# Graph attention over windows of 64 nodes instead of blocks of 128, with queries from a ring in SBUF

## The chip, the cores and the metric

The kernel runs on one core of one Trainium2 chip. The metric is the device time of one execution in microseconds. The kernel before takes 3601.92 us, the median of 3 runs (3598.97 to 3603.53). The core has a matrix engine (PE, its weight loads shown apart as PEld), three engines for elementwise work (DVE, ACT, POOL), and SP, which here only issues transfers. POOL also issues the gathers, which fetch rows of DRAM by a list of indices.

## The reference

Two graph layers run over x with 6250 nodes of 512 features and 106250 edges (src, dst, weight), sorted by dst. All values are 32-bit floats.

```
h  = relu(layernorm(x))
xg = h @ W_gcn                                  # 128 wide
s[d] = sum over edges (src -> d) of weight * xg[src]
x1 = x + (s + b_gcn) @ W_fc.T + b_fc
h1 = relu(layernorm(x1))
Q, K, V = h1 @ Wq, h1 @ Wk, h1 @ Wv             # 8 heads of 64
w_e  = exp(clip(K[src] . Q[dst] / 8, -5, 5))    # one per edge and head
a[d] = sum_e V[src] * w_e / (sum_e w_e + 1e-6)
t = h1 + a
out = x1 + (t - mean(t)) * rsqrt(var(t) + 1e-5) * gamma + beta   # mean, var over the nodes
```

## The kernel before

Every engine has its own instruction stream, written out by hand; the streams meet at semaphores. `run_steps` (line 26) writes each stream as a software pipeline: the body is repeated 4 times (`RING`) or 12 times (`LONG`) in a loop, and `Item(turn, place, by, count)` says which slot a part of the body works on, `by` slots ahead of or behind the current one.

Nodes are grouped in 49 blocks of 128 (`NB`), edges in 416 chunks of 256 (`NC`). A slot is a chunk with a block that it has edges of; there are NS = 416 + 48 = 464 slots, and both layers use the same ones. A slot has two tiles of 128 edges. Tables made at the start (lines 876 to 926) hold for every slot and edge the source row, the destination's number within the block, and the weight, and for every slot its block and whether the slot before has the same block (`same_block`). They are made by comparing slot numbers with counts on DVE and multiplying with the matching columns on PE.

The stages follow one another: tables and first projection (`step0`), then first-layer edges (`edges0`), attention (`step2`), and finishing. In `edges0` POOL gathers two tiles of xg (line 613), DVE makes weighted 0/1 matrices (line 1016), PE multiplies (line 1205), DVE adds into a running block sum (line 1009). When a block ends its x1, h1, Q, K and V are computed. K and V are stored to DRAM as rows of 1024 values (line 520); Q stays in SBUF, in the tensor `att`, which holds 50 strips of 520 columns. Strip b holds the Q of block b − 1 at first and the sums of block b later (512 for V·w, 8 for the weights).

In `step2`, which the change rewrites, one slot does this:

- POOL clips the scores of slot n (line 638), issues two gathers of K and V rows for slot n + 3 (line 625), and multiplies V by the weights for all 8 heads of tile 0 (line 649).
- ACT takes the exponential (line 781), multiplies the 8 heads of tile 1 one by one (line 756), copies the turned 0/1 matrices out of PSUM (line 766) and the gather's indices (line 775).
- DVE multiplies K with the queries of both tiles (line 1044), sums over each head (line 1047), makes two 0/1 matrices edge by node for slot n + 2 (line 1057), and adds the sums of slot n − 2 into `att` (line 1067).
- PE turns 0/1 matrices (line 1234), sums messages by node (line 1244: two halves of 260 columns, both tiles added up in PSUM), and spreads the queries of the block over the edges (line 1254). A 32-bit matmul shows as two instructions.

PE and DVE read the slot's block number from SBUF in each slot (line 468). A gather may overwrite a place of the ring of 4 once both message halves of the slot there are done.

```
ahead.wait(pool, message1_ready, back=RING)
ahead.wait(pool, message0_ready, back=RING)
gather_kv(ahead, 0)
gather_kv(ahead, 1)
...
nc.gpsimd.tensor_tensor(*message_of(it, 0), ALU.mult).then_inc(message0_ready, 1)
```

Finishing divides by the weight sums, adds h1, sums over all nodes with a matrix of ones on PE, subtracts the mean, sums squares likewise, and scales, adds beta and x1 and stores.

Of the kernel before, what the change touches and what calls it, by code (L numbers as in the profile page):

```python
# [13 lines left out]
P = 128  # L14
CHUNK = 2 * P
RING = 4
LONG = 12
f32, i32 = mybir.dt.float32, mybir.dt.int32
# [7 lines left out]
def run_steps(engine, count, ahead, behind, step, ring=RING):  # L26
# [5 lines left out]
    first = -(-(behind + ring) // ring)  # L32
# [15 lines left out]
class Item:  # L48
# [12 lines left out]

    def wait_ring(self, engine, sems, per, back=0):

        if not self.fixed or self.turn - back >= 0:
            engine.wait_ge(sems[self.r], (self.turn + (1 - back)) * per)


def build_program(nc, x, src, dst, edge_weight, W_gcn, b_gcn, W_fc, b_fc, Wq, Wk, Wv, gamma, beta, out):
# [7 lines left out]
    TAIL = N - (NB - 1) * P  # L76
    NC = -(-E // CHUNK)
    NG = -(-NC // P)
    NS = NC + NB - 1
    MODULUS = 1 << NB.bit_length()  # L80
# [4 lines left out]
    HALF = AW // 2  # L85
    COLUMNS = 8
    NONE = NB * P
    assert (NONE + 1) * CHUNK < 1 << 24 and NG * P * CHUNK < 1 << 24
    assert HID == P and NS <= 512 and D == 512

    ctx = ExitStack()
    with ctx:
# [11 lines left out]
        kv_dram = dram("kv_rows", (NB * P, 2 * D))  # L104
        x1_dram = dram("x1_rows", (NB * P, D))
# [8 lines left out]
        att = sb("att", [P, (NB + 1) * AW])  # L114
        rows_of = sb("rows_of", [P, NS, 2], i32)
        dst_in_block = sb("dst_in_block", [P, NS, 2])
        weight_of = sb("weight_of", [P, NS, 2])
        row_number = sb("row_number", [P, 1])
        out_of_order = sb("out_of_order", [1, 1], i32)
        same_block = sb("same_block", [P, NS])  # L120
        block_of = sb("block_of", [1, NS], i32)


        finished = sb("finished", [1, NS], i32)


        group_ends = sb("group_ends", [1, NS], i32)
# [3 lines left out]
        gather_rows = sb("gather_rows", [P, LONG, 2], i32)  # L131
# [8 lines left out]
        ARENA = 2 * RING * 2 * D + RING * 2 * P + 2 * 2 * P + RING * 2 * AW + 2 * 2 * D + 2 * 2 * HEADS  # L140
        ARENA = max(ARENA + GROUP * P, KT * 3 * D + 8 * D + (4 * LONG + GROUP + 1) * P)
# [32 lines left out]
        xg_in = c.take(LONG, 2, HID)  # L174
        onehot_w = c.take(LONG, 2, P)
# [6 lines left out]
        kv_out = c.take(2 * D)  # L182

        c = Carver()
        kv_in = c.take(RING, 2, 2 * D)
        onehot = c.take(RING, 2, P)
# [4 lines left out]
        score = c.take(2, 2, HEADS)  # L191

# [5 lines left out]
        mean_b = c.take(D)  # L198
        scale_b = c.take(D)
        gamma_b = c.take(D)  # L200
        beta_b = c.take(D)


        class TableCarver(Carver):
            def take(self, *shape, dt=f32):
                n = 1
                for s in shape:
                    n *= s
                v = att[:, self.at:self.at + n]
                self.at += n  # L210
                if dt != f32:
                    v = v.bitcast(dt)
                if len(shape) == 2:
                    v = v.rearrange("p (a b) -> p a b", a=shape[0])
                return v
# [7 lines left out]
        slot_no = c.take(NS)  # L223
        chunk_of = c.take(NS)
        block_f = c.take(NS)
        block_base = c.take(NS)
        chunk_no = c.take(NG)
        chunk_end = c.take(NG)
        block_start = c.take(NB - 1)
        passed = c.take(NG, NB - 1)  # L230
        blocks_passed = c.take(NG)
        later = c.take(NG, NS)
        selects = c.take(NG, NS)
        partition_no = c.take(1)
        next_raw = c.take(NG, CHUNK, dt=i32)
        falls = c.take(NG, CHUNK)
        fall_count = c.take(1)

# [5 lines left out]
        edge_in_chunk = c.take(1, CHUNK)  # L244
        row_raw = c.take(CHUNK, dt=i32)
        row_key = c.take(CHUNK)
        at = c.at
        compared = c.take(COLUMNS, CHUNK)
        end_rows = TableCarver(at).take(3, NS)
        assert 3 * NS <= COLUMNS * CHUNK  # L250
# [3 lines left out]
        assert c.at <= (NB + 1) * AW  # L254
# [26 lines left out]
        tables_ready = sem("tables_ready")  # L281
# [138 lines left out]
        def slot_scalar(table, it):  # L420
            return table[:, it.n:it.n + 1] if it.fixed else table[:, bass.ds(it.n, 1)]
# [885 lines left out]
```

## Time and profile before

| | |
|---|---|
| median of 3 runs | 3601.92 us |
| profiled execution, its span | 3595.2 us |
| tables, first projection | 0 to 157.8 us |
| first-layer edges | 157.8 to 1362.3 us (first product at 164.6) |
| last K, Q, V | 1362.3 to 1395.6 us |
| attention, first product to last add | 1395.6 to 3349.5 us |
| finishing | 3349.5 to 3595.2 us |
| busy share of the span | PE 84%, DVE 77%, POOL 69%, ACT 43% |

For the profiled execution only its span is listed: from its first instruction to its last. The runs' times are for other executions, and their median lies 6.7 us above that span. A row of a timeline gives the start, the busy time, the engine, the line of the program, the operation, the output and inputs with their shapes, the number of instructions in the group, and in brackets the idle time before it and what ended it. "PEclk" is the granted clock of the matrix engine as a share of full speed, "DMA" the mean busy share of the 16 transfer engines. "issue" stands for idle time in which the engine waited for nothing that the profile shows.

### The profile page before, as it was taken

The page shows a single profiled execution, that of the slowest core. Times are in us where ns is not written, and L with a number is a line of the kernel's source. Part 1 is how long each engine was busy: PE and PEld are TensorE (multiplying, and loading weights), DVE is VectorE, ACT ScalarE, POOL GpSimd, SP SyncE. Part 2 cuts the span into 40 slices and gives each one's busy share as a digit, 9 for nine tenths or more (in the row PEclk, how much of TensorE's full clock was granted, in tenths as well). Part 3 has the DMA queues.
Part 4 walks back from the last instruction along what each step waited for, and adds up shares of the span by engine and source line. Part 5 has one row for each costly group of instructions (what it writes and reads, how often), then busy time and mean ns, then how long its engine had stood idle before and what let it go on. Part 6 is the DMA issues. An engine that isn't in the chain of part 4 may idle for free. (4 is left out here: it accounts for less than half of the span.)

```text
span 3595.2 us, 63602 instructions
## 1 busy us (share of the span) xinstructions
PE 3018.2 (84%) x10668; PEld 1813.3 (50%) x10669; DVE 2782.8 (77%) x4677; ACT 1554.8 (43%) x6063; POOL 2476.8 (69%) x2871
## 2 busy tenths in 40 slices
PE   5768878888878888999999999999999999999650
PEld 3644444444444444555555555555555555555220
DVE  5644444444444445999999999999999999999989
ACT  2511211211111213666666666666666666666130
POOL 0177777777777773777777777777777777777435
PEclk9878989888889899999999999999999999999985
DMA  4433333333333335777777777777777777777526
GB/s 127 129 90 109 112 101 108 111 102 105 109 101 106 111 102 164 253 252 247 251 247 252 252 247 250 248 252 252 246 251 247 252 252 247 250 247 253 180 82 207
DMA packets 231903, 674.36 MB, mean 188 GB/s; under 512 B 37058, under 2 KB 46014, under 8 KB 231676
## 3 DMA queue, kind: packets, MB, share of 16 engines
q0 software_dynamic: 163328, 547.48, 48.5%
q1 hardware_dynamic: 68348, 124.87, 10.5%
q14 instruction: 208, 1.70, 0.2%
q8 instruction: 19, 0.31, 0.0%
HBM read 604.80 MB, written 67.39 MB: 187 GB/s over the span
## 5 line engine op out<-in xcount | busy, mean ns | idle before, releaser
L625 POOL DMA_INDIRECT arena<-kv_rows,gather_rows x928 | 902.5, 973 | 505.3 <-issue 444.3
L613 POOL DMA_INDIRECT arena<-xg_rows,gather_rows x928 | 887.7, 957 | 451.6 <-issue 223.7
L1244 PE MATMUL bank<-arena 128*128 128x260 f32 x3712 | 927.7, 393 | 115.6 <-DVE att L1067 93.9
L756 ACT ACTIVATE arena<-arena 128x64 f32<-128x64 f32 x3712 | 982.0, 337 | 15.0
L1254 PE MATMUL bank<-att,arena 128*128 x1856 | 875.7, 594 | 2.6 <-ACT arena L766 2.6
L1244 PEld LDWEIGHTS bank<-arena 128*128 128x128 f32 x3712 | 667.1, 189 | 297.5 <-issue 162.1
L1009 DVE SCALAR_TENSOR_TENSOR arena<-arena,same_block,bank 128x128 f32<-128x128 f32 x464 | 159.8, 344 | 571.8 <-PE bank L1205 407.4
L1047 DVE TENSOR_REDUCE arena<-arena 128x16 f32<-128x1024 f32 x464 | 565.9, 1220 | 16.1
L1044 DVE TENSOR_TENSOR arena<-arena,bank 128x1024 f32<-128x1024 f32 x464 | 560.0, 1207 | 19.2 <-PE bank L1254 11.3
L1057 DVE TENSOR_SCALAR arena<-column,dst_in_block 128x128 f32<-128x128 f32 x928 | 551.8, 634 | 9.5 <-PE bank L1244 6.7
L1193 PE MATMUL bank<-arena 128*128 128x512 f32 x1176 | 543.0, 620 | 13.2 <-DVE arena L1002 6.4
L649 POOL TENSOR_TENSOR arena<-arena 128x512 f32<-128x512 f32 x464 | 495.4, 1068 | 12.6 <-ACT arena L781 1.0
L1205 PE MATMUL bank<-arena 128*128 128x128 f32 x1856 | 349.9, 330 | 182.9 <-DVE arena L1009 121.0
L1254 PEld LDWEIGHTS bank<-att,arena 128*128 128x128 f32 x1856 | 351.6, 190 | 257.0 <-issue 231.0
L1205 PEld LDWEIGHTS bank<-arena 128*128 128x128 f32 x1856 | 289.8, 226 | 264.0 <-issue 202.6
L781 ACT ACTIVATE arena<-arena 128x16 f32<-128x16 f32 x464 | 107.6, 232 | 721.7 <-POOL arena L638 721.7
L1193 PEld LDWEIGHTS bank<-arena 128*128 128x128 f32 x1176 | 230.3, 199 | 333.0 <-issue 274.9
L1067 DVE SCALAR_TENSOR_TENSOR att<-att,same_block,bank 128x520 f32 x464 | 344.9, 743 | 4.6 <-PE bank L1244 4.6
L1016 DVE TENSOR_SCALAR arena<-column,dst_in_block,weight_of 128x128 f32<-128x128 f32 x928 | 289.5, 361 | 0.1
L1234 PEld LDWEIGHTS bank<-ident,arena 128*128 128x128 f32 x928 | 111.4, 140 | 277.1 <-DVE arena L1057 198.3
L732 ACT ACTIVATE arena<-arena,b_gcn_col 128x128 f32<-128x128 f32 x49 | 19.7, 402 | 488.1 <-DVE arena L1009 484.8
L727 ACT ACTIVATE gather_rows<-rows_of 128x2 int32 (+1 forms) x464 | 86.3, 201 | 333.1 <-DMA arena<-xg_rows,gather_rows 284.6
(119 smaller groups left out, 1868.6 us busy)
## 6 DMA issues: line engine op xcount, KB each, us to landing
kv_rows<-arena SPq DMA_DIRECT2D x49, 512.0 KB
arena<-in_x_dram SPq DMA_DIRECT2D x96, 256.0 KB, 2.9
arena<-xg_rows,gather_rows POOLq DMA_INDIRECT x928
arena<-kv_rows,gather_rows POOLq DMA_INDIRECT x928, 5.2
x_rows<-arena SPq DMA_DIRECT2D x49, 256.0 KB, 3.2
h_rows<-arena SPq DMA_DIRECT2D x49, 256.0 KB, 3.6
arena<-h_rows SPq DMA_DIRECT2D x49, 256.0 KB, 2.7
arena<-x_rows SPq DMA_DIRECT2D x49, 256.0 KB, 3.0
```

What stands on the lines that cost most here:

```text
L613: pool.indirect_dma_start(out=xg_in[:, it.r, t, :], out_offset=None, in_=xg_dram, in_offset=bass.IndirectOffsetOnAxis(ap=gather_rows[:, it ...
L625: pool.indirect_dma_start(out=kv_in[:, it.r, t, :], out_offset=None, in_=kv_dram, in_offset=bass.IndirectOffsetOnAxis(ap=gather_rows[:, it ...
L649: nc.gpsimd.tensor_tensor(*message_of(it, 0), ALU.mult).then_inc(message0_ready, 1)
L756: last = nc.scalar.activation(message[:, it.r, 1, h, 0:DH], kv_in[:, it.r, 1, D + h * DH:D + (h + 1) * DH], ACT.Copy, scale=message[:, it. ...
L1044: nc.vector.tensor_tensor(product[:, it.r % 2, :, :], kv_in[:, it.r, :, 0:D], bank[:, 2 * (it.r % 2):2 * (it.r % 2) + 2, :], ALU.mult).the ...
L1047: nc.vector.tensor_reduce(score[:, it.r % 2, :, :].rearrange("p t h -> p (t h)"), product[:, it.r % 2, :, :].rearrange("p t (h d) -> p (t ...
L1057: last = nc.vector.tensor_scalar(onehot[:, it.r, t, :], column[:, :], slot_column(dst_in_block, it, t), None, ALU.is_equal)
L1067: nc.vector.scalar_tensor_tensor(to, to, slot_scalar(same_block, it), bank[:, 4:6, 0:HALF], ALU.mult, ALU.add).then_inc(att_added, 1)
L1193: last = nc.tensor.matmul(bank[:, 4 + i, :], h1T[:, k * P:(k + 1) * P], w_qkv[:, k, i * D:(i + 1) * D], start=(k == 0), stop=(k == KT - 1))
L1205: last = nc.tensor.matmul(bank[:, it.r % 2, 0:P], xg_in[:, it.r, t, :], onehot_w[:, it.r, t, :], start=(t == 0), stop=(t == 1))
L1244: last = nc.tensor.matmul(bank[:, 4 + half, 0:HALF], onehot[:, it.r, t, :], message_at[:, it.r, t, half * HALF:(half + 1) * HALF], start=( ...
L1254: last = nc.tensor.matmul(bank[:, 2 * (it.r % 2) + t, :], onehotT[:, it.r % 2, t, :], att[:, bass.ds((b + 1) * AW, D)], start=True, stop=True)
```

## The change

The first layer keeps its slots of two tiles and its tables. Attention gets units of its own: 98 windows of 64 nodes (`NW`) and 831 tiles of 128 edges (`NT`), so 928 tile slots (`TS`) in 464 pairs (`PAIRS`). The two tiles of a pair may belong to different windows.

- The tables for windows are computed after the first projection and before the first-layer edges on DVE and PE, which both hold back the edges until they are done (`windows_ready`). DVE clears `att` at the end of it, since table space lies in it.
- `att` holds sums alone: 98 strips of 260 columns. Nodes of a window lie on partitions 0 to 63 with the first 260 columns of the sums, and on 64 to 127 with the other 260. Q is stored to DRAM by SP, block by block, and SP loads a window's 64 rows back into a ring of 4 places; the other 64 partitions of the ring are zero.
- PE: 0/1 matrices are 128 edges by 64 nodes. Messages are summed tile by tile with four matmuls per pair (two instructions each), one column half to the lower and one to the upper PSUM partitions. Order in a pair: two window reads, queries of pair n + 1, transposes of n + 3, messages of n − 2.
- DVE: product, add of tile 0, one compare for both 0/1 matrices (four pairs ahead), reduce, add of tile 1. Each add has its own window read and covers 260 columns.
- POOL multiplies 5 heads of tile 0 instead of 8, ACT the other 3 and all 8 of tile 1. The index copy is made once in four pairs. The loop's body has 8 places (`TURN`), the rings in SBUF still 4.
- Stores of x1 and h1 are cut in two by window, and Q's store is added; finishing works in the layout of halves, with sums folded and half-width gamma and beta; each block of the output is stored in rows of 256 values.

```diff
-        att = sb("att", [P, (NB + 1) * AW])
+        att = sb("att", [P, NW * HALF])
...
+                    it.wait(sp, q_evacuated)
+                    sp.dma_start(node_rows(q_dram, it.n), q_out).then_inc(kv_stored, 16)
+                    it.wait(sp, kv_stored, per=32)
...
+                    slots = sp.value_load(slots_through[0:1, bass.ds(turn * QR + (place - QR), 1)], min_val=1, max_val=TS)
+                    sp.wait_ge(queries_ready, (slots + 1) // 2)
+                    sp.dma_start(q_ring[0:WINDOW, place * D:(place + 1) * D],
+                                 q_dram[bass.ds((turn * QR + place) * WINDOW, WINDOW), :]).then_inc(q_loaded, 16)
...
-                    nc.gpsimd.tensor_tensor(*message_of(it, 0), ALU.mult).then_inc(message0_ready, 1)
+                    nc.gpsimd.tensor_tensor(*message_of(it, 0, POOL_HEADS), ALU.mult).then_inc(message0_ready, 1)
...
+            scaled_heads = [(0, h) for h in range(POOL_HEADS, HEADS)] + [(1, h) for h in range(HEADS)]
...
+            for t in range(2):
+                last = nc.vector.tensor_tensor(passed[:, t * NG:(t + 1) * NG, :], last_dst(t, n),
+                                               window_start.unsqueeze(1).broadcast_to([P, NG, n]), ALU.is_ge)
...
+                        last = nc.vector.tensor_scalar(later[h][:, 2 * j + t, 0:high - low], slot_no[:, low:high],
+                                                       chunk_end[:, t * NG + g:t * NG + g + 1], None, ALU.is_gt)
...
+            nc.vector.memset(att[:, 0:NW * HALF - 9 * NS], 0.0).then_inc(windows_ready, 1)
...
+                def add_tile(t):
+                    window = slot_window(dve, ended, t)
+                    wait_tile(dve, att_summed, ended, t)
+                    wait_tile(dve, att_added, ended, (t + 1) % 2, back=1 - t)
+                    to = att[:, bass.ds(window * HALF, HALF)]
+                    nc.vector.scalar_tensor_tensor(to, to, pair_scalar(same_window, ended, t), bank[:, 4 + t, 0:HALF],
+                                                   ALU.mult, ALU.add).then_inc(att_added, 1)
...
-                        last = nc.vector.tensor_scalar(onehot[:, it.r, t, :], column[:, :],
-                                                       slot_column(dst_in_block, it, t), None, ALU.is_equal)
+                    nc.vector.tensor_tensor(onehot[:, later.r, :, :],
+                                            column[:, 0:WINDOW].unsqueeze(1).broadcast_to([P, 2, WINDOW]),
+                                            pair_columns(dst_in_window, later).unsqueeze(2).broadcast_to([P, 2, WINDOW]),
+                                            ALU.is_equal).then_inc(onehot_ready, 1)
...
+                    windows = [slot_window(pe, it, t) for t in range(2)]
+                    pe.wait_ge(q_loaded, windows[1] * 16 + 16)
...
-                    for half in range(2):
-                        for t in range(2):
-                            last = nc.tensor.matmul(bank[:, 4 + half, 0:HALF], onehot[:, it.r, t, :],
-                                                    message_at[:, it.r, t, half * HALF:(half + 1) * HALF],
-                                                    start=(t == 0), stop=(t == 1))
-                    last.then_inc(att_summed, 1)
+                        wait_tile(pe, att_added, it, t, back=1)
+                        for half in range(2):
+                            last = nc.tensor.matmul(bank[half * WINDOW:(half + 1) * WINDOW, 4 + t, 0:HALF],
+                                                    onehot[:, it.r, t, :],
+                                                    message_at[:, it.r % RING, t, half * HALF:(half + 1) * HALF],
+                                                    start=True, stop=True)
+                        last.then_inc(att_summed, 1)
```

## Rows read from the trace of the kernel before

**Rows 1.** Windows: busy us and instructions per engine, clock, DMA share, GB/s

```profile
164.50:218.40 53.90, 29.06 (x92) 21.50 (x93) 20.95 (x68) 6.55 (x26) 40.79 (x44) 0.50 0.27 70
218.40:1362.30 1143.90, 929.50 (x3178) 532.94 (x3176) 525.50 (x1698) 220.14 (x709) 843.66 (x882) 0.89 0.36 105
1500.00:3300.00 1800.00, 1691.61 (x6002) 1043.26 (x6001) 1771.91 (x2145) 1119.91 (x4717) 1361.33 (x1716) 1.00 0.77 250
```

**Rows 2.** Timeline of POOL over one attention slot: start, us, engine

```profile
2002.75 1.07 POOL L649 TENSOR_TENSOR arena<-arena 128x512 f32<-128x512 f32 x1
2003.78 0.20 POOL L638 TENSOR_SCALAR arena<-arena 128x16 f32<-128x16 f32 x1
2004.72 1.01 POOL L625 DMA_INDIRECT arena<-kv_rows,gather_rows  x1 [0.73 <-issue]
2006.03 0.94 POOL L625 DMA_INDIRECT arena<-kv_rows,gather_rows  x1 [0.30 <-issue]
2006.99 1.06 POOL L649 TENSOR_TENSOR arena<-arena 128x512 f32<-128x512 f32 x1
```

**Rows 3.** Waits from 1500 to 3300: total us, times, longest

```profile
ACT arena L781 <- POOL arena L638: 667.4, 429, 3.4
...
POOL arena L625 <- DVE arena L1047: 8.4, 4, 2.1
```

**Rows 4.** Timeline of DVE over the same slot

```profile
2000.55 1.21 DVE L1044 TENSOR_TENSOR arena<-arena,bank 128x1024 f32<-128x1024 f32 x1
2001.79 1.22 DVE L1047 TENSOR_REDUCE arena<-arena 128x16 f32<-128x1024 f32 x1
2002.93 1.18 DVE L1057 TENSOR_SCALAR arena<-column,dst_in_block 128x128 f32<-128x128 f32 x2
2004.03 0.74 DVE L1067 SCALAR_TENSOR_TENSOR att<-att,same_block,bank 128x520 f32 x1
```

**Rows 5.** All instructions of line 1057: ns minimum, median and maximum

```profile
L1057 DVE TENSOR_SCALAR arena<-column,dst_in_block x928: 272/281/1805, 1387.4 to 3335.3; 128x128 f32<-128x128 f32 x186
```

**Rows 6.** Timeline of PE over the same slot

```profile
2004.26 0.38 PE L1234 MATMUL bank<-ident,arena 128*128 128x128 f32 x2
2004.92 1.99 PE L1244 MATMUL bank<-arena 128*128 128x260 f32 x8 [0.28 <-DVE att L1067]
2006.75 1.88 PE L1254 MATMUL bank<-att,arena 128*128 x4
2008.46 0.38 PE L1234 MATMUL bank<-ident,arena 128*128 128x128 f32 x2
```

**Rows 7.** Timeline of ACT over the same slot

```profile
2000.14 1.06 ACT L756 ACTIVATE arena<-arena 128x64 f32<-128x64 f32 x4
2001.11 0.36 ACT L766 ACTIVATE arena<-bank 128x256 f32<-128x256 f32 x1
...
2004.10 0.23 ACT L781 ACTIVATE arena<-arena 128x16 f32<-128x16 f32 x1 [1.58 <-POOL arena L638]
```

**Rows 8.** Part 5 of the page: busy us, mean ns, idle before

```profile
L1009 DVE SCALAR_TENSOR_TENSOR arena<-arena,same_block,bank 128x128 f32<-128x128 f32 x464 | 159.8, 344 | 571.8 <-PE bank L1205 407.4
```

**Rows 9.** PE's sequencer, all instructions of line 468, ns as above

```profile
L468 PEldq FUSED_REGOPS  x916: 42/146/151, 1388.4 to 3336.8; - x184
...
L468 PEldq TENSOR_LOAD <-block_of x464: 295/302/327, 1388.1 to 3336.4; - x155
```

**Rows 10.** Gathers of line 625, issue to landing

```profile
DMA to landing us min/median/max: 4.1/5.2/6.3
```

**Rows 11.** Timelines of the tables (24 to 52) and of 158 us

```profile
24.37 1.57 DVE L885 TENSOR_SCALAR att<-att 128x464 f32<-128x464 f32 x4
...
33.11 18.95 PE L1141 MATMUL bank<-att 128*128 128x464 f32 x48 [2.34 <-DVE att L890]
...
158.25 0.48 DVE L964 MEMSET att<- 128x512 f32 x1
```

**Rows 12.** Part 6 of the page: issues, KB each, us to landing

```profile
x_rows<-arena SPq DMA_DIRECT2D x49, 256.0 KB, 3.2
```

More of the change, by code:

```diff
@@ L15 @@
 CHUNK = 2 * P
+WINDOW = P // 2
 RING = 4
@@ L23, with run_steps @@
 CLIP = 5.0
-def run_steps(engine, count, ahead, behind, step, ring=RING):
-    first = -(-(behind + ring) // ring)
+def run_steps(engine, count, ahead, behind, step, ring=RING, peeled=None):
+    first = -(-(behind + ring) // ring) if peeled is None else peeled
     last = max(first, (count - 1 - ahead) // ring)
@@ L60, in wait, with wait_gathered @@
             engine.wait_ge(sem, (self.n + (1 - back)) * per)
+    def wait_gathered(self, engine, sems, per=32):
+        if not self.fixed or 0 <= self.n:
+            engine.wait_ge(sems[self.r], (self.turn + 1) * per)
     def wait_ring(self, engine, sems, per, back=0):
@@ L191, in build_program @@
         score = c.take(2, 2, HEADS)
+        q_ring = c.take(QR * D)
         c = Carver()
@@ L197, in build_program, with halves @@
         recip_z = c.take(NB, HEADS)
[L198 to L215, printed above, removed]
+        mean_b = c.take(HD)
+        scale_b = c.take(HD)
+        gamma_b = c.take(HD)
+        beta_b = c.take(HD)
+        def halves(count, blocks):
+            half = -(-count // 2)
+            found = []
+            for low, high in ((0, half), (half, count)):
+                reach = range(max(0, low - blocks + 1) // CHUNK, min(NG - 1, (high - 1) // CHUNK) + 1)
+                assert high - low <= 512 and (reach[0] * CHUNK - 1 + blocks - 1 < low or reach[0] == 0)
+                found.append((low, high, reach))
+            return found
+        window_halves = halves(TS, NW)
+        widest = max(high - low for low, high, reach in window_halves)
+        groups = max(len(reach) for low, high, reach in window_halves)
         c = TableCarver()
@@ L776, in step2 @@
                                          ACT.Copy).then_inc(index2_ready, 1)
-                it = Item(turn, place, 0, NS)
+                it = Item(turn, place, 0, PAIRS, TURN)
                 if it.exists:
                     it.wait(act, clipped)
-                    it.wait(act, att_summed, back=RING)
-                    nc.scalar.activation(message[:, it.r, :, :, DH], score[:, it.r % 2, :, :], ACT.Exp,
+                    it.wait(act, att_summed, back=RING, per=2)
+                    nc.scalar.activation(message[:, it.r % RING, :, :, DH], score[:, it.r % 2, :, :], ACT.Exp,
@@ new lines, in _ @@
+            last.then_inc(window_later_ready, 1)
+            dve.wait_ge(window_counted, 1)
+            for h, (low, high, reach) in enumerate(window_halves):
+                last = nc.vector.tensor_scalar(chunk_of[:, low:high], bank[:, h, 0:high - low],
+                                               float(reach[0] * CHUNK), None, ALU.add)
+            link(last)
+            for h, (low, high, reach) in enumerate(window_halves):
+                for j, g in enumerate(reach):
+                    for t in range(2):
+                        last = nc.vector.tensor_scalar(selects[h][:, 2 * j + t, 0:high - low], chunk_of[:, low:high],
+                                                       tile_no[:, t * NG + g:t * NG + g + 1], None, ALU.is_equal)
```

491 lines of the change are left out of this document (321 added, 170 removed).

## The prediction

> **What bounds the kernel now.** I read the busy times, then the windows by stage. Attention, from 1395.6 to 3349.5, is 54% of the span; in its steady 1800 us DVE is busy 98%, PE 94%, POOL 76%, at granted clock 1.00 (2.4 GHz), and the first layer runs at 0.89 after a start at 0.50 [rows 1]. In those 1800 us 429 slots pass, so a slot takes 1800/429 = 4.196 us [rows 1, 3]. The busy shares name DVE, yet the timeline of a slot shows POOL closing the loop [rows 2]: message product 1.07, clip, 0.73 of "issue", two gather issues with 0.30 between, and the next message product 4.24 after the last, in a turn that holds the loop's end. None of POOL's gaps there is a wait for an engine. The waits agree: POOL waits for DVE's score 8.4 us in the whole 1800, while ACT waits 667 for POOL's clip [rows 3]. DVE's own slot is 1.21 product, 1.22 reduce, two onehot compares and a 0.74 add [rows 4]; the compares take 272 ns at least but the pair takes 1.18, the first ending with POOL's message product [rows 2, 4, 5]. So some 0.9 us of DVE's 98% is waiting for POOL. PE is second: 0.38 + 1.83 + 1.71 = 3.92 of matmuls, read from start to start, and a 0.28 wait for the add [rows 6].
>
> **POOL's part.** The trips stay 464 (831 tiles in 98 windows are 928 tile slots), and so do the clip and the gathers. Its message product falls from 8 heads to 5, 512 to 320 elements. In proportion it takes 0.67; on a line through the clip (16 elements, 0.20) and the product (512, 1.07) it takes 0.73 [rows 2]. I take 0.70, a gain of 0.37; against 4.196 that is 3.83. The extremes, 0.40 and 0.34, give 3.80 and 3.86.
>
> **Does another engine then come first?** ACT takes the 3 heads: four heads take 1.06, so 11 take 2.9, with Exp 0.23 and copy 0.36 that is 3.5 [rows 7]: below 3.83, and its 1.58 wait for the clip shrinks. DVE: product 1.21, reduce 1.22, two adds of 260, one onehot of 128. The nearest row for an add is the first layer's (128 elements, 0.344); with 520 in 0.743 the line gives 0.48 each [rows 4, 8]. The onehot lies between 0.27 and 0.34 [rows 5, 8]. Sum 3.7 by durations. A start-to-start reading gives 0.66 for the old add, so about 3.5. If the onehot still ran into POOL's product, up to 0.73 more would come, 4.2 in all; but it now stands ahead of the reduce, which POOL's next clip waits for, and therefore about 1.5 us before that product ends: I charge nothing. The Trainium skill, "SBUF — State Buffer", section "SBUF: two separate sides", says that a DVE operation with two SBUF inputs and a GpSimd operation that reads SBUF lock each other out, the later one blocking fully; the long compares are such a block in size, and the new form, two SBUF tensors, would not escape it.
>
> PE: the message matmuls remain 8 of 260 columns, 1.83 if the two column halves follow one another; side by side five eighths, 1.14. Queries and transposes stay at 1.71 and 0.38 [rows 6]. PE is 3.2 to 3.92; wholly serial it is 0.09 above POOL's 3.83, so I put the period at 3.85, nearer to POOL. Each pair has two window reads on PE and two on DVE where there was one of each. A read is 0.30 and two register operations of 0.04 to 0.15 follow it, so 0.38 to 0.60; I take 0.60 [rows 9]. DVE's are hidden behind product and reduce. PE's 1.2 us lie under matmuls already issued, if the queue is long enough: the two tiles' message matmuls last 1.83, one tile's 0.92. I take them as hidden; uncovered they cost up to 1.2.
>
> The gathers land 5.2 us after issue (4.1 to 6.3) [rows 10]. From the second gather's issue to the clip of its pair pass the rest of that turn, 0.96 + 0.70, and two periods, 9.4 in all [rows 2]. Landing and then product, add, onehot and reduce (3.2) need 8.4: 1.0 us is left at the median and nothing at 6.3. DMA is busy 0.77 [rows 1]; the shorter period makes it 0.84, plus 128 KB of queries every five pairs, another 0.02. Sum: a period of 3.85, 464 × (4.196 − 3.85) = 161 us gained. Bounds of the unknown: 3.77 (POOL also loses most of its loop's end, with eight places to a turn) to 4.08 (rival a).
>
> **The window tables, added before layer 0's edges.** A chain where DVE and PE alternate. DVE: two compares of 388 elements, a reduce of 776 and a small sum, at 1.2 ns per element as in the product of 1024 [rows 4] and a start each, about 2.3; ten 464-wide compares at 1.57/4 = 0.39 (3.9), then PE's 20 matmuls at 0.39 (18.95/48) with a slower beginning, 9.3; copies 1.3, ten selects 3.9; PE's 40 matmuls 15.6; the last copies 2.8 [rows 11]. From 157.8 that ends at 197. Then one memset of 98 × 260 − 9 × 464 = 21304 columns: 512 took 0.485, so 20 at most [rows 11]. PE starts its first edges at about 218 instead of 164.5: 53 later. Not all is lost. Between 164.5 and 218.4 PE was busy 29 of 54 us at granted clock 0.50 (1.2 GHz), and POOL 41, at POOL's pace of a gather in some 1.3 us [rows 1, 2]. Meanwhile POOL now fills its 12 places, 31 us of gathers; PE then takes these slots at about 1 us each and catches up some 19. Net +34, between 25 (a memset of longer rows may be quicker, more is caught up) and 53. After that PE is busy 930 of 1144 us, and the delay stays [rows 1].
>
> **The rest.** The Q store is 256 KB more per block on SP, as large as the store that lands in 3.2 us; kv_free waits for it too, with a block's 24 us to spare, so nothing until the last block, where the gathers start some 3 later [rows 12]. The stores of x1 and h1 in four 1 KB-run transfers lie beside the same 24 us. SP's own queue in attention holds only the query windows, about 14 pairs ahead; its wait delays nobody else. Finishing: two folds of two small operations (0.3 to 0.7 each), half-width tables, and output rows in 1 KB pieces where DMA is not yet full: +3 (0 to 12). Extra clears at the start lie under the edge load. Peeled loops: 0 ± 5.
>
> **Sum.** −161 + 34 + 3 + 3 = −121 on the profiled span of 3595.2, so 3474; the median of the runs lies 6.7 above that span, which I keep: 3481.
>
> **Rivals.** (a) PE becomes the bound: halves one after the other, the chain of adds or one drain per pair costing about 0.16 (the 0.16 by which a group's last result trails the next start: 1.99 against 1.83 [rows 6]). Then 3.92 + 0.16 = 4.08: 464 × 0.116 = 54 gained, 40 added: 3588. For: PE is 94% busy and only 0.1 above POOL's new period; against: different output partitions need not wait for one another. (b) Gathers land late, as 6.3 at more DMA load: about 0.1 us per pair, 3.95: −114 + 40, 3528. For: the slack of 1.0; against: DMA still below 0.9.
> (c) Slower: PE's window reads lie bare. They stand at the head of a pair and the queue behind them holds only one tile's 0.92 us of matmuls when the second tile's wait is released late, so 1.20 − 0.92 = 0.28 at least comes on top of 3.92: 4.20, +2 + 40, 3644; all bare it would be 5.12 and 4071. It decides from 4.196 − 40/464 = 4.11, that is from 0.19 us bare. For: PE has little spare; against: the one read of today costs nothing that the timeline shows [rows 6].
> (d) Not faster: changing from 128-wide query weights to 64-wide onehot weights and back empties the array twice a pair, 2 × 0.16 on a serial 3.92: 4.24, +20 + 40: 3662. No row of before holds such a change. The Trainium skill, "TensorEngine Tiling (Array Packing)", section "Key Properties", says that changing the tiling mode drains TensorE, and also that tiles run independently: by its first sentence (d), by its second 1.14 for the messages, and together 3.5, under POOL. That the column halves don't run side by side, the change not doing what it says, is within (a), (c) and (d).
>
> **Chances.** Forecast 0.57, own range 3455 to 3510; (a) 0.15, (b) 0.12, (c) 0.08, (d) 0.08. The low end takes 3.77 per pair, 25 for the tables and nothing for the rest: 3429. Upward the range goes to 3595, past (a) and (b) and a tables stage of +53; it leaves out (c) and (d). A measurement here tells 0.2%, 7 us, from no change. Faster 0.81 (forecast, a, b less the edge of a), within 0.04, slower 0.15.
>
> **What would show it.** Right: POOL's message product near 0.70 and its period near 3.83, still without waits for engines; DVE with idle time; PE with idle time for the first time; first-layer products from about 218; attention 464 × 3.85 = 1786 long. Wrong: gaps in PE named "issue" between adds and queries (c); message matmuls further apart than 0.23 each (d, a); product waiting on gathers (b); the onehot longer than 0.4 (the collision I excluded); POOL's product above 0.8; the clock below 1.00 in attention.

## The result, and the profile after

The changed kernel takes 3549.62 us, median of 4 runs (3545.50 to 3560.22), against 3600.44 for the kernel before on the same chip: a ratio of 0.9867, 95% interval 0.9852 to 0.9883. It is 1.3% faster. The time lies inside the wide range (3429 to 3595) but outside the forecast's own (3455 to 3510): the gain is 51 us where 121 were forecast. Times and ratios below leave out executions of a second, slow state, which was one here (6337.55 us, of own_tables).

The profiled execution has a span of 3543.8 us, 51.4 less than before. By stages, read from the first and the last row of each stage in the two traces:

| | before | after | difference | forecast |
|---|---|---|---|---|
| start of the first-layer products | 164.6 | 225.1 | +60.5 | +53 |
| start of the queries of attention | 1389.1 | 1472.7 | +83.6 | +37 |
| attention, first query to last add | 1960.4 | 1828.0 | −132.4 | −161 |
| finishing | 245.7 | 243.1 | −2.6 | +3 |

The first fence is the windows of the changed kernel, by stage; columns as in [rows 1].

```profile
225.10:1439.70 1214.60, 956.11 (x3268) 556.43 (x3268) 564.54 (x1772) 225.31 (x723) 864.53 (x904) 0.88 0.39 111
1500.00:3300.00 1800.00, 1486.33 (x6418) 632.79 (x6418) 1535.74 (x2291) 1494.14 (x6077) 1310.26 (x1829) 1.00 0.84 273
```

In attention PE falls from 94% to 83% and DVE from 98% to 85%, while POOL stays nearly where it was, 73% ([rows 1]: 76%). An engine that is busy three quarters of the time and whose share hardly moves is the one to look at. Its timeline in the changed kernel:

```profile
2000.07 0.74 POOL L773 TENSOR_TENSOR arena<-arena 128x320 f32<-128x320 f32 x1
2000.77 0.20 POOL L761 TENSOR_SCALAR arena<-arena 128x16 f32<-128x16 f32 x1
2001.61 1.01 POOL L748 DMA_INDIRECT arena<-kv_rows,gather_rows  x1 [0.64 <-issue]
2002.92 0.94 POOL L748 DMA_INDIRECT arena<-kv_rows,gather_rows  x1 [0.30 <-issue]
2003.89 0.74 POOL L773 TENSOR_TENSOR arena<-arena 128x320 f32<-128x320 f32 x1
```

The order and the gaps are those of [rows 2]; the product alone is shorter, 0.74 for 1.07, and the period is 3.82. The timelines of DVE and PE over the same pair:

```profile
2001.13 1.22 DVE L1229 TENSOR_TENSOR arena<-arena,bank 128x1024 f32<-128x1024 f32 x1 [0.37 <-PE bank L1443]
2002.27 0.48 DVE L1220 SCALAR_TENSOR_TENSOR att<-att,same_window,bank 128x260 f32 x1
2002.66 0.28 DVE L1236 TENSOR_TENSOR arena<-column,dst_in_window 128x128 f32<-128x128 f32 x1
2002.87 1.21 DVE L1242 TENSOR_REDUCE arena<-arena 128x16 f32<-128x1024 f32 x1
2003.99 0.47 DVE L1220 SCALAR_TENSOR_TENSOR att<-att,same_window,bank 128x260 f32 x1
2005.01 1.22 DVE L1229 TENSOR_TENSOR arena<-arena,bank 128x1024 f32<-128x1024 f32 x1 [0.54 <-PE bank L1443]
```

```profile
2002.89 1.98 PE L1443 MATMUL bank<-arena 128*128 x4 [0.66 <-DVE arena L1229]
2004.71 0.38 PE L1452 MATMUL bank<-ident,arena 128*64 128x128 f32 x2
2005.02 1.10 PE L1462 MATMUL bank<-arena 128*64 128x260 f32 x8
```

DVE's compare takes 0.28 where the pair took 1.18 [rows 4], and an add of 260 takes 0.48. PE's eight message matmuls take 1.10 for 1.99 [rows 6], and where the queries follow at once (24 pairs) 1.03 from start to next start for 1.83: the column halves do run side by side. By the Trainium skill, "TensorEngine Tiling (Array Packing)", section "Key Properties", tiles run in parallel and a change of tiling mode drains the engine. The trace agrees with the first. For the second it shows 1.82 from the queries' start to the first 64-wide transpose, where [rows 6] has 1.71 between 128-wide ones (medians 1.82 and 1.72 over some 450 pairs each); that 0.1 fits, and no run here isolates it.

So each predicted saving arrived, and PE and DVE stand still while POOL goes round. The question is what windows bought, and what their preparation cost.

### The profile page after: what moved, and what is told of

It is laid out like the page before. It is cut to its first block and busy times, and to the rows that moved or that the text cites. A ratio compares the mean times of both kernels' runs of the same rounds, so it can differ in the third digit from the quotient of the medians.

```text
span 3543.8 us, 71899 instructions
## 1 busy us (share of the span) xinstructions
PE 2723.6 (77%) x10748; PEld 1345.2 (38%) x10749; DVE 2476.8 (70%) x4728; ACT 1855.2 (52%) x7107; POOL 2334.5 (66%) x2872
## 5 line engine op out<-in xcount | busy, mean ns | idle before, releaser
L904 ACT ACTIVATE arena<-arena 128x64 f32<-128x64 f32 x5104 | 1269.1, 334 | 15.1
L1443 PE MATMUL bank<-arena 128*128 x1856 | 922.5, 620 | 310.6 <-DVE arena L1229 226.8
L1443 PEld LDWEIGHTS bank<-arena 128*128 128x128 f32 x1856 | 315.5, 189 | 743.3 <-issue 743.3
L1182 DVE SCALAR_TENSOR_TENSOR arena<-arena,att,bank 128x128 f32<-128x128 f32 x464 | 159.4, 344 | 563.2 <-PE bank L1409 399.2
L1462 PE MATMUL bank<-arena 128*64 128x260 f32 x3712 | 517.8, 398 | 9.4 <-DVE att L1220 8.6
L1220 DVE SCALAR_TENSOR_TENSOR att<-att,same_window,bank 128x260 f32 x928 | 441.6, 476 | 3.4 <-PE bank L1462 3.1
L1409 PEld LDWEIGHTS bank<-arena 128*128 128x128 f32 x1856 | 291.4, 226 | 283.7 <-issue 225.8
L1397 PEld LDWEIGHTS bank<-arena 128*128 128x128 f32 x1176 | 233.2, 202 | 344.2 <-issue 279.7
L773 POOL TENSOR_TENSOR arena<-arena 128x320 f32<-128x320 f32 x464 | 345.3, 744 | 12.7 <-ACT arena L900 1.0
L1462 PEld LDWEIGHTS bank<-arena 128*64 128x64 f32 x3712 | 223.1, 136 | 183.3 <-issue 83.2
L1189 DVE TENSOR_SCALAR arena<-column,att 128x128 f32<-128x128 f32 x928 | 286.0, 364 | 2.6
L1452 PE MATMUL bank<-ident,arena 128*64 128x128 f32 x928 | 178.2, 274 | 6.2 <-DVE arena L1236 6.2
```

Of the source, the lines that this page charges most:

```text
L773: nc.gpsimd.tensor_tensor(*message_of(it, 0, POOL_HEADS), ALU.mult).then_inc(message0_ready, 1)
L904: last = nc.scalar.activation(message[:, it.r % RING, t, h, 0:DH], kv_in[:, it.r % RING, t, D + h * DH:D + (h + 1) * DH], ACT.Copy, scale= ...
L1189: last = nc.vector.tensor_scalar(onehot_w[:, 2 * it.r + t, :], column[:, :], slot_column(dst_in_block, it, t), slot_column(weight_of, it, ...
L1220: nc.vector.scalar_tensor_tensor(to, to, pair_scalar(same_window, ended, t), bank[:, 4 + t, 0:HALF], ALU.mult, ALU.add).then_inc(att_added, 1)
L1397: last = nc.tensor.matmul(bank[:, 4 + i, :], h1T[:, k * P:(k + 1) * P], w_qkv[:, k, i * D:(i + 1) * D], start=(k == 0), stop=(k == KT - 1))
L1409: last = nc.tensor.matmul(bank[:, it.r % 2, 0:P], xg_in[:, 2 * it.r + t, :], onehot_w[:, 2 * it.r + t, :], start=(t == 0), stop=(t == 1))
```

## The experiments

Ratios are to the kernel before on the same chip (3588.87 to 3594.47 there), with 95% intervals where there were several rounds. "Period" is from one message product of POOL to the next, over all 463 turns of attention in the trace; a turn is long if it is more than 0.15 above the median. The expectations below count the same turns from printed timelines, which run some of them together (46 of 459 for the changed kernel), so their means differ by up to 0.01.

| kernel | time | ratio | period, median / mean | long turns of 463 |
|---|---|---|---|---|
| before | 3600.44 | 1 | 4.14 / 4.194 | 11 |
| changed | 3549.62 | 0.9867 (0.9852 to 0.9883) | 3.82 / 3.916 | 47 |
| heads8 | 3694.45 | 1.0274 (1.0250 to 1.0299) | 4.14 / 4.254 | 36 |
| before_heads5 | 3447.21 | 0.9597 (0.9581 to 0.9613) | 3.83 / 3.877 | 13 |
| before_heads4 | 3423.99 | 0.9539 (0.9523 to 0.9555) | 3.80 / 3.824 | 10 |
| own_tables | 3505.05 | 0.9747 (0.9728 to 0.9767) | 3.82 / 3.919 | 50 |
| no_late_clear | 3527.23 | 0.9835 (0.9811 to 0.9860) | 3.82 / 3.916 | 49 |
| own_no_clear | 3496.28 | 0.9733 (0.9712 to 0.9754) | 3.82 / 3.933 | 56 |
| own_no_clear_heads4 | 3481.60 | 0.9689 (0.9672 to 0.9706) | 3.74 / 3.900 | 119 |
| q_loads_split4 | 3480.58 | 0.9685 (0.9669 to 0.9701) | 3.73 / 3.882 | 112 |
| no_q_loads | 3529.20 | one run | 3.81 / 3.855 | 11 |
| q_loads_one_row | 3523.80 | one run | 3.81 / 3.862 | 20 |
| no_window_reads | 3524.80 | one run | 3.81 / 3.855 | 13 |
| heads4_no_q_loads | 3442.42 | one run | 3.71 / 3.797 | 64 |

### Which part of the change makes the gain: heads8 and before_heads5

```diff
 # heads8, from the changed kernel
-    POOL_HEADS = 5
+    POOL_HEADS = 8
 # before_heads5, from the kernel before: 5 heads of tile 0 on POOL, 11 heads on ACT
-    kv_in[:, it.r, t, D:2 * D].rearrange("p (h d) -> p h d", h=HEADS)
+    kv_in[:, it.r, t, D:D + 5 * DH].rearrange("p (h d) -> p h d", h=5)
...
+    scaled_heads = [(0, 5), (0, 6), (0, 7)] + [(1, h) for h in range(HEADS)]
```

> The changed kernel with POOL multiplying all 8 heads of tile 0 again and ACT only tile 1; windows, column halves and everything else stay. Theory (POOL's turn sets the pace): POOL's period goes back from a median of 3.82 to about 4.14 and attention takes 464 x 0.32 = 148 us longer, so about 3695, slower than the kernel before; DVE and PE get more idle time. Rival (the gain came from PE's shorter message matmuls and DVE's one compare): the period stays below 4.0 and the time below 3630.

> The kernel before with one part of the change alone: POOL multiplies 5 heads of tile 0 instead of 8, ACT the other 3 and the 8 of tile 1. Theory (POOL sets the pace, and PE is second with 3.92 us of matmuls and a 0.28 wait for the add): the period falls from 4.14 only to PE's own turn, 3.92 to 4.20, so the time lies between 3500 and 3600, and PE has no idle time left but the add's 0.28. Rival (heads alone make the gain): POOL's period becomes 3.82 as in the changed kernel, the time 3600 - 148 = 3452.

With all heads back on POOL the windows lose: 4.14 again, and 2.7% slower than the kernel before. With the head split alone, blocks of 128 and no windows, the kernel is 4.0% faster, three times the gain of the whole change. For heads8 the theory held (3694 for 3695; its four runs spread over 22 us, so the last digit is luck). For before_heads5 the rival held (3447 for 3452), and my theory of PE as second bound was wrong in one point, as the timelines of PE and, for its compares and add, of DVE in before_heads5 show:

```profile
2002.76 1.88 PE L1257 MATMUL bank<-att,arena 128*128 x4
2004.47 0.38 PE L1237 MATMUL bank<-ident,arena 128*128 128x128 f32 x2
2004.81 1.99 PE L1247 MATMUL bank<-arena 128*128 128x260 f32 x8
2006.64 1.88 PE L1257 MATMUL bank<-att,arena 128*128 x4
```

```profile
2003.25 0.75 DVE L1060 TENSOR_SCALAR arena<-column,dst_in_block 128x128 f32<-128x128 f32 x2
2003.92 0.74 DVE L1070 SCALAR_TENSOR_TENSOR att<-att,same_block,bank 128x520 f32 x1
```

The 0.28 wait for the add in [rows 6] is gone: POOL's product is shorter, so the pair of compares that runs into it lasts 0.70 at the median instead of 1.18 [rows 4], and the add comes in time. PE needs 1.71 + 0.34 + 1.83 = 3.88 here, and the period is 3.83 at the median: beside POOL's 3.82 that is a tie. What windows save on PE (0.7 us per pair) is worth at most 0.02 us of the mean period at 5 heads (3.877 here, 3.855 with windows and without their query loads, below).

### The first layer: own_tables and no_late_clear

A first-layer block ends with a bias operation on ACT. Its starts at the third and the 48th block, in the kernel before, the changed one and own_tables, each from the timeline:

```profile
237.92 0.40 ACT L732 ACTIVATE arena<-arena,b_gcn_col 128x128 f32<-128x128 f32 x1 [1.59 <-issue]
1339.66 0.40 ACT L732 ACTIVATE arena<-arena,b_gcn_col 128x128 f32<-128x128 f32 x1 [12.91 <-DVE arena L1009]
```

```profile
283.49 0.40 ACT L856 ACTIVATE arena<-arena,b_gcn_col 128x128 f32<-128x128 f32 x1 [11.60 <-DVE arena L1182]
1421.42 0.40 ACT L856 ACTIVATE arena<-arena,b_gcn_col 128x128 f32<-128x128 f32 x1 [13.44 <-DVE arena L1182]
```

```profile
281.93 0.40 ACT L855 ACTIVATE arena<-arena,b_gcn_col 128x128 f32<-128x128 f32 x1 [11.42 <-DVE arena L1181]
1381.40 0.40 ACT L855 ACTIVATE arena<-arena,b_gcn_col 128x128 f32<-128x128 f32 x1 [12.94 <-DVE arena L1181]
```

The changed kernel is 45.6 us late at the third block and 81.8 at the 48th, so it loses 36 us inside a layer whose matmuls did not change. own_tables is 44.0 late and then 41.7.

```diff
 # own_tables, from the changed kernel; slots_through now lies over w_fc_rows
-        c = TableCarver(NW * HALF - 9 * NS)
-        first_rows = c.take(NS, 2, dt=i32)
-        dst_in_block = c.take(NS, 2)
+        first_rows = sb("first_rows", [P, NS, 2], i32)[:, :, :]
+        dst_in_block = sb("dst_in_block", [P, NS, 2])[:, :, :]
...
 # no_late_clear, from the changed kernel
-            nc.vector.memset(att[:, 0:NW * HALF - 9 * NS], 0.0).then_inc(windows_ready, 1)
+            nc.vector.memset(att[:, at + NG * CHUNK:NW * HALF - 9 * NS], 0.0)   # at the start
```

> The changed kernel, but the six tables of the first layer stand in SBUF tensors of their own again instead of at an offset inside att; nothing else is moved (att's end is cleared at the start instead). In the changed kernel the first layer's blocks take 0.75 us longer each than before (the delay grows from 45.6 us at block 2 to 81.8 at block 47), and DVE's sequencer shows 1295 register operations ahead of the weighted compares instead of 864. Theory A (offsets inside att cost DVE a register operation per slot, on the chain DVE to PE that bounds this layer): the operations go back to 864, add to compare goes from 0.31 back to 0.26 us, the drift shrinks to 0.2 us per block or less, and the time falls by 25 to 35 us, to about 3520. Theory B (the added Q store and the stores cut in four slow the block's end): the drift stays 0.7 to 0.8 and the time stays within 5 us of 3549.

> The changed kernel, but att's part that holds no tables is cleared at the very start, where DVE waits for the edges, and the clear at the end of the window tables (about 20 us on DVE, with PE waiting) is left out. Theory (PE's late start of the first layer is only partly caught up, and what is late after two blocks stays late): first-layer products start at about 206 instead of 225, attention starts 15 to 19 us sooner, time about 3532. Rival (POOL's gathers bound the first blocks, so an earlier start of PE waits for them): the products start sooner but the delay after block 2 stays above 40 us, and the time falls by less than 6 us.

Theory A held, and the gain was larger than forecast (1.2% of 3593, 43 us, for 25 to 35). The rows of the weighted compare on DVE's sequencer, for the kernel before, the changed one and own_tables (count, then ns minimum, median and maximum):

```profile
L1016 DVEq FUSED_REGOPS  x864: 69/72/106, 231.7 to 1338.6; - x173
```

```profile
L1189 DVEq FUSED_REGOPS  x1295: 53/93/123, 243.5 to 1420.5; - x185
```

```profile
L1188 DVEq FUSED_REGOPS  x888: 69/72/106, 242.1 to 1380.3; - x178
```

With tables that are tensors of their own, two such operations go with a slot, one per compare; with tables at different offsets in `att` it is three, two of some 95 ns and one of some 55. That fits a second index to compute, though the trace doesn't show the registers. Added up they take 67.0, 106.3 and 68.9 us, 39 more in the changed kernel beside the 36 us that it loses, while the compares themselves last the same in all three (341, 342 and 341 ns at the median). Not all of the 39 lie bare: from the start of the add to that of the compare pass 0.264 and 0.312 us (means over 460 slots each), 0.05 × 464 = 23 us on the DVE and PE chain that bounds this layer. The operation ahead of the add grew from 53 to 64 ns, 5 us more; the rest of the 36, 0.75 per block in all, was not traced. Theory B, the added stores, is out: they are unchanged in own_tables.

no_late_clear gave what the theory said and a little more: products from 202.1 (206 expected), the delay at the third block 22.4 instead of 45.6, attention 21.5 sooner (15 to 19 expected), 3527. The clear that it leaves out:

```profile
205.97 17.81 DVE L1137 MEMSET att<- 128x21304 f32 x1 [4.50 <-issue]
```

The 4.50 ahead of it ends on nothing that the profile names, but it goes with the clear: the first products come 23.0 sooner, which is 17.8 + 4.5, and 0.7 from a first projection that ends earlier.

### Both repairs, and more heads off POOL: own_no_clear, own_no_clear_heads4, before_heads4

own_no_clear is the two diffs above together; the other two set the heads on POOL to 4.

> Both repairs of the changed kernel together: the first layer's tables in SBUF tensors of their own, and att cleared at the start. Theory (the two costs lie one after the other on the way to attention): the delay after block 2 is 22 us and stays flat, attention starts at about 1411, 61 us sooner than in the changed kernel, and the ratio to the kernel before is 0.9867 - 61/3593 = 0.970, about 3485. Rival (with the drift gone POOL's gathers bound the layer, and the earlier start is given back): below 50 us of gain, 3500 or more.

> The kernel own_no_clear with POOL multiplying 4 heads and ACT 12. POOL's product takes 0.13 less. Theory (with windows, POOL still sets the pace at 3.82 and PE has 0.5 us of idle time per pair): median period 3.69, attention 50 to 60 us shorter, about 3430, below the 3447 of the kernel before with 5 heads on POOL. Rival (the gathers' landing and the loop from product to queries come first): the median stays above 3.77 or late gathers take it back, time 3465 or more.

> The kernel before with POOL multiplying 4 heads of tile 0, ACT the other 4 and the 8 of tile 1. Theory (blocks of 128 leave PE 3.84 us of matmuls per slot, 99% busy with 5 heads on POOL): the period stays at 3.83 to 3.85, the time 3440 to 3450, no gain over 5 heads; here alone the shorter message matmuls of windows would be needed. Rival (PE's 3.84 contain waits for POOL): the period falls to 3.7 and the time to 3390.

The two delays add up nearly: queries start at 1417.0, 55.7 sooner than in the changed kernel (61 expected), and the delay is flat, 27.6 at the third block and 26.0 at the 48th. Nearly all of what is missing lies ahead of the layer: the first projection's last copy comes at 164.34 instead of 158.81, and the cause of that stays open. The time of 3496 lies between the two theories and the gain, 0.0134 of 3593 or 48 us, below the rival's 50: attention came out 7 us longer (1835.4 for 1828.0), so the rival's bound was met without its mechanism. With 4 heads neither theory was right in full: the windows' median fell to 3.74 but the mean only to 3.900, and the time to 3482, so the rival holds in the main. Blocks with 4 heads went from 3.877 to 3.824 and to 3424, 16 us below the theory's band: PE is busy 99% there, and its turn is nearer to 3.80 than to 3.85. This is the best version found: 4.6% faster than the kernel before, 3.3% faster than the changed one, by the head split alone.

### Why windows have long turns: no_q_loads, q_loads_one_row, q_loads_split4, no_window_reads, heads4_no_q_loads

```diff
 # no_q_loads: only the first four windows are loaded
-                    sp.dma_start(q_ring[0:WINDOW, place * D:(place + 1) * D],
-                                 q_dram[bass.ds((turn * QR + place) * WINDOW, WINDOW), :]).then_inc(q_loaded, 16)
...
-                    pe.wait_ge(q_loaded, windows[1] * 16 + 16)
+                    pe.wait_ge(q_loaded, 16 * QR)
 # q_loads_one_row: one of 64 rows
+                    sp.dma_start(q_ring[0:1, place * D:(place + 1) * D],
+                                 q_dram[bass.ds((turn * QR + place) * WINDOW, 1), :]).then_inc(q_loaded, 16)
 # q_loads_split4: four loads of 16 rows one after the other (4 heads on POOL)
+                    for part in range(4):
+                        sp.dma_start(q_ring[16 * part:16 * part + 16, place * D:(place + 1) * D],
+                                     q_dram[bass.ds((turn * QR + place) * WINDOW + 16 * part, 16), :]).then_inc(q_loaded, 16)
...
 # no_window_reads: no_q_loads, and queries from the ring's first two places
-                    windows = [slot_window(pe, it, t) for t in range(2)]
+                    windows = [0, 0]
...
```

> The changed kernel without the loads of query windows after the first four; the later windows' queries are left out. With windows POOL's period is above its median by more than 0.15 in 46 of 459 turns (44 us in all), with blocks and 5 heads in 11 (19 us). Theory (the loads of 128 KB on the transfer engines make gathers land late): fewer than 20 long turns and an average period below 3.88. Rival (the gathers are late because 3.82 leaves them less time, or the waits of the pair's order do it): 35 or more long turns and 3.90 or more.

> The changed kernel with every window's load, after the first four, cut to its first row (2 KB instead of 128); the same transfers are issued and waited for, the other rows' queries are left out. Theory (bytes of the query loads make the gathers land late): as without the loads, some 11 long turns of POOL and an average period of 3.86. Rival (the wait for a loaded window, against a number read by PE, makes them, not the bytes): 35 or more long turns and 3.90 or more, as in the changed kernel.

> The kernel own_no_clear_heads4 with every query window loaded in four transfers of 32 KB, one after the other, instead of one of 128 KB. Theory (a gather is late when all of a window's rows stand ahead of its own in the transfer queues): fewer long turns, average 3.80, about 3430. Rival (it is the sum of the bytes, or four times as many transfers disturb four times as often): the average stays at 3.90 or more, the time within 10 us of 3482 or above.

> The kernel no_q_loads with PE's two window reads per pair left out as well: queries always come from the first two places of the ring, so the right queries are left out. In the changed kernel PE stands still 0.4 to 0.7 us ahead of every pair's queries though the product they wait for is long done, which fits the two reads (0.30 each, with two register operations each) lying bare. Theory (they lie bare, but PE's 3.2 us of matmuls leave room, so POOL still sets 3.82): PE's gaps ahead of the queries no longer appear as idle time of weight loads of 1.6 us per pair, DVE waits for queries less, the median period stays 3.81 and the average falls by 0.03 at most. Rival (PE's reads are part of the closed turn): the median falls below 3.75.

> The kernel own_no_clear_heads4 without the loads of query windows after the first four; the later windows' queries are left out. There 113 of 448 turns of POOL are long and the average period is 3.91 at a median of 3.74. Theory (what the windows free on PE is worth something, and the query loads take it back): median 3.69, average below 3.76, attention shorter by 70 us or more. Rival (with 3.7 us per pair the gathers have too little time even without query loads): 60 or more long turns, average 3.82 or more, which is no better than the 3.82 of before_heads4.

Without the loads 11 turns are long instead of 47 and the mean falls from 3.916 to 3.855, 28 us over 464 pairs; with the same number of loads and waits but one row each, 20 and 3.862 (one execution each). The landings say the same. From the issue of a pair's second gather to its landing (the last update of its semaphore in the trace) more than 6.0 us pass in 47 of 464 pairs of the changed kernel, in 6 without the loads, in 3 with one row each and in 3 of before_heads5. So the loads' rows do most of it, not the waits, though they are few: 98 × 128 KB = 12.8 MB in all, beside the 547 MB that the gathers of both layers move.

Not every long turn is a late gather. Of the 47, nine are the rare turn of 1.6 that the last section tells of; in 21 the wait of DVE's product ended with a gather's landing, in 13 with PE's queries, and 11 of these 13 were issued at the first of the eight places of PE's loop. PE waiting for a window's own load is no rival: each window had landed at least 48 us before the load that the end of the window ahead of it releases was issued.

Splitting each load in four left the time the same and the mean at 3.882 for 3.900, so that theory's forecast (3.80, 3430) fell. Its mechanism did not: landings above 6.0 us fell from 43 to 5 of 464, and long turns in which the product waited for a gather from 30 to 2. But 112 turns are long for 119, and in 96 of them the product's wait ended with PE's queries (71 before). With 4 heads, then, late gathers alone are not what makes turns long; what makes PE late there, and less so without the loads, stays open.

How a late gather becomes a long turn is seen here, first DVE and then POOL of the changed kernel:

```profile
2070.76 1.22 DVE L1229 TENSOR_TENSOR arena<-arena,bank 128x1024 f32<-128x1024 f32 x1 [1.34 <-DMA arena<-kv_rows,gather_rows]
2071.90 0.48 DVE L1220 SCALAR_TENSOR_TENSOR att<-att,same_window,bank 128x260 f32 x1
2072.29 0.87 DVE L1236 TENSOR_TENSOR arena<-column,dst_in_window 128x128 f32<-128x128 f32 x1
2073.09 1.21 DVE L1242 TENSOR_REDUCE arena<-arena 128x16 f32<-128x1024 f32 x1
```

```profile
2071.92 0.94 POOL L748 DMA_INDIRECT arena<-kv_rows,gather_rows  x1 [0.30 <-issue]
2072.89 0.86 POOL L773 TENSOR_TENSOR arena<-arena 128x320 f32<-128x320 f32 x1
2074.49 0.20 POOL L761 TENSOR_SCALAR arena<-arena 128x16 f32<-128x16 f32 x1 [0.74 <-DVE arena L1242]
```

The product starts after 1.34 of idle time, where 0.4 to 0.5 is usual. The compare then comes late in the issue of POOL's second gather, lasts until 0.30 after that issue ends (2072.86) and into POOL's product, and the clip waits 0.74 for the reduce. A lateness of about 1 us eats the slack and adds 0.9 to the turn. Within the issue of the first gather the compare is not stretched:

```profile
1603.72 1.01 POOL L748 DMA_INDIRECT arena<-kv_rows,gather_rows  x1 [0.63 <-issue]
...
1604.42 0.28 DVE L1236 TENSOR_TENSOR arena<-column,dst_in_window 128x128 f32<-128x128 f32 x1
```

PE's window reads do lie bare. With the reads, and then without them, over 1600 to 3100 (no_q_loads, then no_window_reads; busy, mean, idle before):

```profile
L1435 PE MATMUL bank<-arena 128*128 x1556 | 769.8, 617 | 246.0 <-DVE arena L1221 206.0 <-issue 33.2 <-ACT arena L876 5.1
```

```profile
L1435 PE MATMUL bank<-arena 128*128 128x512 f32 x1556 | 774.4, 620 | 12.0 <-ACT arena L876 10.0
```

The 246 us ahead of the queries, 0.63 per pair, were put down to DVE's product, which had been done long before; they vanish with the reads. The median stays 3.81: POOL hides them at 5 heads.

heads4_no_q_loads had neither theory's numbers exactly: 3.71 and 3.797, with 64 long turns. In 48 of these the wait of DVE's product ends with queries that PE issues at the first of the loop's eight places, and most of them are some 0.4 above the median. There PE's idle time ahead of the queries is 1.05 us at the median for 0.47 elsewhere, with the loop's branch and both reads bare; no run took the reads out at 4 heads. The kernel stands beside before_heads4's 3.824: even with the loads left out, windows gain 0.03 us a pair over blocks (16 us of attention, 1772.7 for 1789.0), and their preparation costs more, since attention starts 42 us later (1425.3 for 1382.9).

## Why the prediction was wrong

The bound was right: POOL's product and its fixed gaps set the pace, and 512 to 320 elements gave 0.74, the line's 0.73, where 0.70 was taken. That 3.83 was forecast and 3.82 is the median is in part luck: 3.83 is a mean, 4.196, less 0.37, while the product and the median both fell by 0.32. Two readings were off without harm: a pair of the old compares that meets nothing lasts 0.48, so 0.7 of DVE's slot was waiting and not 0.9; and PE's 3.92 held waits of 0.1, since blocks turn in 3.80 with 4 heads. Right, too, were the side-by-side halves, 0.48 for an add, 0.28 for the onehot, ACT below the pace, finishing.

- **"After that PE is busy 930 of 1144 us, and the delay stays"** failed, and it is the largest single error, 36 us. It costed the tables' new place at nothing. The delay grew from 45.6 to 81.8 us within the layer; own_tables, which takes the tables out of `att`, holds it at 44.0 and 41.7, with the register operations on DVE back to two per slot from three.
- **"PE starts its first edges at about 218 ... 53 later"**, net +34: measured 60.5 and 45.6, 12 us short. The catching-up was 15 for 19. The clear took 17.8 for 20; PE's sixteen matmuls of 97 columns (1.92), the later end of the first projection (1.2) and the 4.50 were not in the sum.
- **"a period of 3.85"**: the mean is 3.916, 464 × 0.066 = 31 us. The step that failed is the one that set the query loads at 0.02 of DMA share and priced them no further: without them the mean is 3.855. Rival (b) had the mechanism, gathers landing late, at 3.95; it came in with the forecast, not in its place.
- **"I charge nothing"** for the onehot against POOL's product was right in 445 of 464 pairs. In the other 19 it took over 0.4: 12 of them stand behind a gather that landed late and 7 behind late queries, and they run into the product (0.87 above).
- **Rival (c)** was right that the reads lie bare (0.63 a pair) and wrong that this decides: serial halves were its premise, and PE had 0.7 to spare. **(a)** did not occur, and of **(d)** the trace shows 0.1 a pair for 0.32.

These sum to 36 + 12 + 29 (132 for 161), less 1 at the last block and 6 in finishing: the 70 that are missing of 121. What the prediction did not ask is what the windows add to the head split. Its own rows allowed the answer: with POOL at 3.83 and PE at 3.92, both from [rows 2, 6], the split alone had to bring most of the gain.

## What to carry to other kernels

Where one engine closes the loop, price each part of a change against that engine alone; here one part (heads moved from POOL to ACT) gave 4.0 to 4.6%, and the rest of the change gave back two thirds of the 4.0. What windows took off PE was worth next to nothing while POOL set the pace. Compare means with means: a median hides turns that are long now and then, here 0.1 us of the period. A table moved into a shared buffer changes the index arithmetic of each loop that reads it: compare register operations on the sequencers before and after. And when a repair leaves the time as it was, look whether it cured what it was aimed at: the split loads did.

## What the runs showed of the hardware that was not expected

- A DVE compare with two SBUF inputs is not stretched by a gather's issue on POOL as such: in 213 pairs of the changed kernel (after 1500 us) it overlapped the issue of the first gather and took at most 0.29 us. It is stretched, to 0.91 at most, where it starts some 0.35 or more into the second gather's issue, behind which the product stands ready, or in the product itself. What follows decides how long: it ends 0.3 us after that issue with 5 heads in POOL's product, 0.2 with 4 and 1.25 with 8. The Trainium skill, "SBUF — State Buffer", section "SBUF: two separate sides", has the lock between such an operation and a GpSimd operation that reads SBUF; the trace agrees for the product. Why DVE is held already during the end of the second issue stays open.
- Where the tables stand at offsets in a shared tensor, DVE's register operations ahead of the weighted compare rose from 864 to 1295 and from 67 to 106 us, a single one 0.05 to 0.12, and the layer lost 36 us over 464 slots, 0.08 each.
- In every kernel here one turn of POOL in 50 (windows) or 54 (blocks) is 1.6 us or more longer: in before 5.9 us every 227, in before_heads5 5.6 every 209, in no_q_loads 5.4 every 193. The gap between the pair's two issues is then 1.9 (windows) or 2.1 (blocks) instead of 0.30. What it is stays open.
